# The last group of a load: one transfer of 128 partitions, or one of 64 and eight of 8

## The chip, the cores and the metric

The kernel runs on the 8 NeuronCores of one Trainium2 chip, each with its own share of the rows and no exchange between them. The metric is the device time of the slowest core in microseconds (us). Five engines of a core work side by side: TensorE (PE, matrix products and transposes), VectorE (DVE), ScalarE (ACT), GpSimd (POOL) and SyncE (SP), which here issues all DMA transfers. The transfers themselves are carried out by 16 DMA engines of the core.

## The reference

The input `x` has shape (2, 128, 256, 256). It is normalized in 32 groups of 8 channels, with mean and variance over a whole image; then a banded attention with 4 heads runs along the third axis, and its result is added to `x`:

```python
g = v.reshape(B, H, W, 32, C // 32)
m, s = mean(g, (1, 2, 4)), var(g, (1, 2, 4))
n = (g - m) / sqrt(s + 1e-5)
qkv = n.reshape(B * T, F, C) @ w_in.T + b_in
scores = einsum('bhid,bhjd->bhij', q, k) / sqrt(64)
attn = softmax(where(abs(i - j) <= 16, scores, -inf))
y = einsum('bhij,bhjd->bhid', attn, v) @ w_out.T + b_out
return x + y
```

The point that matters here: no core can start its first product before it has the statistics of its whole image, and so has read all of it, although it computes only a quarter of the image's rows.

## The kernel before

Four cores share an image. Each gets its own 32 rows (`x_own`) and the image's other 96 rows (`x_rest`), the latter for the statistics alone. All are loaded through `stat_ring`, a ring of three slots of 4 MB.

The load stage has units of falling size. The own rows come first (two units of 4 MB, line 375 on); TensorE transposes them and ScalarE keeps them. Then come units of `x_rest`, 4 MB at first and 2 MB at the end (`TAIL`). Their statistics are taken in place, by VectorE (`take_stats`, line 1025) and with ScalarE's help (`sum_stats`, line 768). The last 6 MB are 12 groups of 512 KB, called quads (`QUADS`, line 28). A quad is 128 rows of 4 KB, one for each partition. It goes another way: TensorE transposes it in 8 steps of 128 x 128 into two halves of PSUM (`turn_quad`, line 497), and one statistics instruction for each half reads it there, on VectorE (`take_half`, line 1033) or for some on ScalarE (line 783). The halves go round in four banks of PSUM, so a half waits for the statistics of the half four places before it. The last two quads are all VectorE's.

SP issues every load in the order of the program: the units, the 12 quads (line 387), and behind them the weights and constants: the first part of `w_in`, `w_out`, `b_in`, the rest of `w_in`, the mask and `b_out` (lines 390 to 395). Each transfer adds to a semaphore as its parts arrive, 16 when it is complete. For each quad there is one semaphore, and TensorE waits until it has 16:

```python
pe.wait_ge(quad_in[q], 16)
```

After the last quad's statistics VectorE combines all sums (`finish`, lines 1055 to 1082), and gets mean and inverse deviation. With these ScalarE and VectorE scale the weights, and TensorE starts the first projection (`project_first`). In between TensorE folds the bias in with `w_out` and `b_in` (`carry_bias`). From there on 16 pairs of rows run through projections, scores, weighting and output; in that stage TensorE is the busy engine.

Of the kernel before, what the change touches and what calls it, by code (L numbers as in the profile page):

```python
# [14 lines left out]
P = 128  # L15
# [12 lines left out]
QUADS = 12  # L28
# [22 lines left out]


def banded_attention(nc, x_own, x_rest, w_in_t, w_out_t, b_in_c, b_out_r, mask_d, unit_mine_d, _, out):

    OWN, SEQ, C = x_own.shape
# [32 lines left out]
    def source(u):  # L88


        if u < own_units:

            tokens = own_flat[P * WHOLE * u:P * WHOLE * (u + 1)]
            return tokens.rearrange("(n p j) c -> p n (j c)", p=P, j=TT)
        first = P * (sum(UNITS[:u]) - sum(UNITS[:own_units]))
        tokens = rest_flat[first:first + P * UNITS[u]]
        return tokens.rearrange("(p j) c -> p (j c)", p=P)

    def quad_source(q):

        first = P * (sum(UNITS[own_units:]) + TT * q)
        return rest_flat[first:first + P * TT].rearrange("(p j) c -> p (j c)", p=P)

    with ExitStack() as ctx:
# [6 lines left out]
        def sem(name):  # L111
            return ctx.enter_context(nc.semaphore(name))
# [56 lines left out]
        def place(u):  # L169

            return sum(UNITS[:u]) // WHOLE, sum(UNITS[:u]) % WHOLE

        def slot(u):
            n, start = place(u)
            return stat_ring[:, n % SLOTS, C * start:C * (start + UNITS[u])].rearrange("p (j c) -> p j c", c=C)

        def landing(u):

            if u < own_units:
                return slot(u).rearrange("p (n j) c -> p n (j c)", j=TT)  # L180
            return slot(u).rearrange("p j c -> p (j c)")

        def quad_place(q):
            return (sum(UNITS) + TT * q) // WHOLE, (sum(UNITS) + TT * q) % WHOLE

        def quad(q):
            n, start = quad_place(q)
            return stat_ring[:, n % SLOTS, C * start:C * (start + TT)]
# [30 lines left out]
        quad_in = [sem(f"quad_in{i}") for i in range(QUADS)]  # L219
# [82 lines left out]
        def piece_in(piece):  # L302

            if piece >= WHOLES:
                return small_in[piece - WHOLES], 16
            return stat_in[piece % SLOTS], 16 * (piece // SLOTS + 1)
# [25 lines left out]
        def residual_of(t):  # L332

            return x_raw[:, t].rearrange("p k (r c) -> p (k r) c", c=C)
# [6 lines left out]
        def summed_before(piece):  # L341

            return sum(helped.stop - helped.start for _, helped in map(groups_of, range(own_units, piece)))

        def is_act(q, k):

            return k == KH - 1 and q in BY_ACT
# [3 lines left out]
        def taken_before(half):  # L351

            return sum(not is_act(*h) for h in HALVES[:half])

        def half_bank(half):
            return ring[:, half % (2 * KH)]
# [8 lines left out]
        @block.sync  # L365
        def _(sp):
            def wait_for_slot(before):
                if before >= 0:

                    sp.wait_ge(stat_taken, before + 1)  # L370
                    if before < own_units:
                        sp.wait_ge(x_turned, KH * PAIRS_OF_UNIT * (before + 1))
                    else:
                        sp.wait_ge(lane_summed, 2 * summed_before(before + 1))

            def load_stat(u):
                wait_for_slot(place(u)[0] - SLOTS)
                sp.dma_start(landing(u), source(u)).then_inc(piece_in(u)[0], 16)

            load_stat(0)  # L380
            sp.dma_start(unit_mine[:], unit_mine_d).then_inc(first_in, 16)
            for u in range(1, len(UNITS)):
                load_stat(u)
            for q in range(QUADS):
                if quad_place(q)[1] == 0:
                    wait_for_slot(quad_place(q)[0] - SLOTS)
                sp.dma_start(quad(q), quad_source(q)).then_inc(quad_in[q], 16)  # L387

            w_in_rows = w_in_t.rearrange("(k p) n -> p k n", p=P)
            sp.dma_start(w_in[:, :, W_PARTS[0]], w_in_rows[:, :, W_PARTS[0]]).then_inc(w_in_in[0], 16)  # L390
            for dst, src in ((w_out[:], w_out_t.rearrange("(k p) n -> p k n", p=P)), (b_in[:], b_in_c)):
                sp.dma_start(dst, src).then_inc(late_in, 16)
            sp.dma_start(w_in[:, :, C:W3], w_in_rows[:, :, C:W3]).then_inc(w_in_in[1], 16)
            sp.dma_start(mask[:], mask_d).then_inc(mask_in, 16)
            sp.dma_start(b_out[:], b_out_r).then_inc(b_out_in, 16)

            def load_residual(t):

                sp.wait_ge(xlo_made, t + 1)
                if t >= 2:  # L400

                    sp.wait_ge(res_made, t - 1)
                sp.dma_start(residual_of(t), x_pairs[:, t]).then_inc(residual_in[t % 2], 16)

            def store(t):
                sp.wait_ge(y_kept, TOGETHER * (t + 1))
                sp.dma_start(out_pairs[:, t], residual_of(t)).then_inc(y_out, 16)

            for t in range(LAST):
                load_residual(t)  # L410
                if t == LAST - 1:
                    load_residual(LAST)
                if t >= 2:
                    store(t - 2)

            def store_rows(t, rows):
                sp.dma_start(out_pairs[:, t, rows], residual_of(t)[:, rows]).then_inc(y_out, 16)

            ROW = TT // 2
            for u in range(TOGETHER):  # L420
                sp.wait_ge(y_added, u + 1)
                store_rows(LAST - 2, slice(ROW * u, ROW * (u + 1)))
            kept = TOGETHER * (LAST - 2)
            for u in range(TOGETHER):
                sp.wait_ge(y_kept, kept + u + 1)
                store_rows(LAST - 1, slice(ROW * u, ROW * (u + 1)))
            for n, rows in enumerate((slice(0, ROW), slice(ROW, ROW + 1), slice(ROW + 1, TT))):
                sp.wait_ge(y_kept, kept + TOGETHER + n + 1)
                store_rows(LAST, rows)

            sp.wait_ge(y_out, 16 * (LAST - 2 + 2 * TOGETHER + 3))

        @block.tensor
        def _(pe):
# [47 lines left out]

            def turn_quad(q):

                pe.wait_ge(quad_in[q], 16)
                for k in range(KH):
                    half = KH * q + k
                    before = half - 2 * KH
                    if before >= 0 and is_act(*HALVES[before]):

                        pe.wait_ge(turned_summed, 2 * (BY_ACT.index(before // KH) + 1))
                    elif before >= 0:

                        pe.wait_ge(turned_taken, taken_before(before) + 1)
                    for j in range(TT):
                        first = C * j + P * k
                        last = pe.transpose(half_bank(half)[:, P * j:P * (j + 1)], quad(q)[:, first:first + P], unit)
                    last.then_inc(half_turned, 1)
# [249 lines left out]
        def _(act):  # L748
# [7 lines left out]
            def sum_stats(piece):  # L756

                u = piece
                _, helped = groups_of(piece)
                act.wait_ge(*piece_in(piece))  # L760
                for g in range(helped.start, helped.stop):
                    first = GS * g
                    for n, function in enumerate((ACT.Identity, ACT.Square)):

                        done = 2 * (summed_before(piece) + g - helped.start) + n
                        if done >= 3:
                            act.wait_ge(lane_summed, done - 2)
                        act.activation(trash(done)[:, 0:UNITS[u] * GS].rearrange("p (j c) -> p j c", c=GS),  # L768
                                       slot(piece)[:, :, first:first + GS], function, bias=minus_first[:, g:g + 1],
                                       accum_out=lane_sum[:, n, u - own_units, g:g + 1]).then_inc(lane_summed, 1)  # L770
# [506 lines left out]
def build_program(arrays, rows, seq, channels):  # L1277
    nc = bass.Bass("TRN2", target_bir_lowering=False)
    args = [nc.dram_tensor(f"in_{n}", a.shape, mybir.dt.from_np(a.dtype), kind="ExternalInput").ap()
            for n, a in arrays.items()]  # L1280
    out = nc.dram_tensor("out", [rows, seq, channels], F32, kind="ExternalOutput").ap()
    banded_attention(nc, *args, out)
    return nc
# [30 lines left out]
```

## Time and profile before

| | us |
|---|---|
| median of 3 runs | 372.07 (371.6 to 373.37) |
| the profiled execution | 372.81 |
| its span on the slowest core, core 1 | 371.3 |
| spans of the 8 cores | 369.2 to 371.3 |

The span is the time from a core's first instruction to its last; the rest of the execution's time lies around it. Busy shares of the span on core 1 are PE 84%, DVE 74%, ACT 55% and POOL 39%. In the chain of work that ended last PE has 64%, DMA 16% and DVE 5%. A row of a timeline or a group of instructions names line, engine, operation and tiles, with the idle time before it and what ended that idle time in square brackets. A wait for several things is put down to the one that came last by the profile; where the engine named had long been done, it was another, often a DMA.

### The profile page before, as it was taken

The page shows a single profiled execution, that of the slowest core. Times are in us where ns is not written, and L with a number is a line of the kernel's source. Part 1 is how long each engine was busy: PE and PEld are TensorE (multiplying, and loading weights), DVE is VectorE, ACT ScalarE, POOL GpSimd, SP SyncE. Part 2 cuts the span into 40 slices and gives each one's busy share as a digit, 9 for nine tenths or more (in the row PEclk, how much of TensorE's full clock was granted, in tenths as well). Part 3 has the DMA queues.
Part 4 walks back from the last instruction along what each step waited for, and adds up shares of the span by engine and source line. Part 5 has one row for each costly group of instructions (what it writes and reads, how often), then busy time and mean ns, then how long its engine had stood idle before and what let it go on. Part 6 is the DMA issues. An engine that isn't in the chain of part 4 may idle for free.

```text
span 371.3 us, 11063 instructions; the slowest of 8 cores (369.2 to 371.3 us)
## 1 busy us (share of the span) xinstructions
PE 311.0 (84%) x4370; PEld 265.6 (72%) x4370; DVE 275.7 (74%) x522; ACT 202.7 (55%) x425; POOL 144.1 (39%) x111
## 2 busy tenths in 40 slices
PE   0086635137979999999999999999999999999997
PEld 0074434125967778988889888898888988889886
DVE  0097668599777898877686876868768687788895
ACT  0099999698437556365362643626346173460660
POOL 1010010010013997827447283562936639253011
PEclk9999975556798999999999999999999999999999
DMA  7999999999980310404133040441404314061006
GB/s 188 324 342 362 342 332 346 316 331 333 333 264 19 101 58 2 104 14 116 45 72 98 20 116 25 93 90 28 115 4 114 77 42 114 3 171 56 7 4 171
DMA packets 23075, 52.82 MB, mean 142 GB/s; under 512 B 1136, under 2 KB 18288, under 8 KB 22256
## 3 DMA queue, kind: packets, MB, share of 16 engines
q1 hardware_dynamic: 23024, 52.12, 46.8%
q8 instruction: 35, 0.57, 0.7%
q14 instruction: 16, 0.13, 0.2%
HBM read 43.72 MB, written 8.39 MB: 140 GB/s over the span
## 4 chain that ended last, share of the span: by engine, by line
PE 64%; DMA 16%; issue 8%; DVE 5%; SPq 3%; ACT 3%; DVEq 0%; ACTq 0%
PE ring L436 44%; DMA stat_ring<-in_x_rest 11%; PE ps_y L436 11%; PE ps_o L436 8%; DMA unit_mine<-in_unit 5%; SPq L387 3%; PE ring L453 1%; ACT x_raw L752 1%; ACT w_lo L768 1%; DVE prob L1208 1%; DVE v_sb L1169 1%; DVE total L1204 1%; DVE probT L1215 0%; DVE peak L1133 0%; DVE score L1128 0%
## 5 line engine op out<-in xcount | busy, mean ns | idle before, releaser
L436 PE MATMUL ring<-xT,w_hi 128*128 128x512 f32 x384 | 122.5, 403 | 0.2 <-DVE v_sb L1169 0.2
L436 PEld LDWEIGHTS ring<-xT,w_hi 128*128 128x128 f32 x384 | 70.1, 189 | 20.9 <-issue 4.8
L1025 DVE BATCH_NORM_STATS2 lane_stat<-stat_ring 128x6 f32<-128x256 f32 (+1 forms) x214 | 60.1, 365 | 33.0 <-DMA stat_ring<-in_x_own 20.3
L436 PE MATMUL ring<-xT,w_lo 128*128 128x512 f32 x192 | 75.0, 397 | 0.0
L956 POOL TENSOR_TENSOR xT<-x_centred,xT 128x1024 fp32r<-128x1024 f32 x15 | 35.9, 2396 | 79.7 <-ACT xT L793 79.1
L848 ACT ACTIVATE oT<-ps_o 128x1024 fp32r<-128x1024 f32 x14 | 14.4, 1028 | 81.3 <-PE ps_o L436 81.3
L952 POOL TENSOR_SCALAR x_centred<-x_raw,neg_mean 128x512 f32<-128x512 f32 x30 | 54.7, 1830 | 5.6 <-DVE xT L1099 5.6
L819 ACT ACTIVATE q_apart<-ring,bq 64x512 f32<-64x512 f32 x62 | 42.1, 681 | 2.1 <-PE ring L436 1.4
L453 PE MATMUL ring<-unit_mine,stat_ring 128*128 128x128 f32 x128 | 20.9, 301 | 25.9 <-DMA unit_mine<-in_unit 18.8
L436 PE MATMUL ps_y<-wo_hi,oT 128*128 128x256 f32 x224 | 42.6, 282 | 0.0
L436 PEld LDWEIGHTS ring<-xT,w_lo 128*128 128x128 f32 x192 | 36.1, 188 | 8.8 <-issue 0.3
L768 ACT ACTIVATE w_lo<-stat_ring,minus_first 128x256 fp32r<-128x256 f32 (+1 forms) x84 | 37.4, 447 | 5.3 <-DMA stat_ring<-in_x_rest 5.1
L943 POOL TENSOR_TENSOR x_raw<-x_raw,b_out 128x1024 f32<-128x1024 f32 x16 | 38.3, 2398 | 4.5 <-DMA x_raw<-in_x_own 4.4
L453 PEld LDWEIGHTS ring<-unit_mine,stat_ring 128*128 128x128 f32 x128 | 15.5, 155 | 31.0 <-issue 31.0
L436 PEld LDWEIGHTS ps_y<-wo_hi,oT 128*128 128x128 f32 x224 | 35.6, 189 | 0.7
L793 ACT ACTIVATE xT<-x_raw,neg_mean 128x512 fp32r<-128x512 f32 x32 | 21.4, 715 | 25.4 <-PE ring L436 25.4
L436 PE MATMUL ring<-k_sb,q_apart 128*64 128x64 f32 x1024 | 33.4, 224 | 0.0
L436 PE MATMUL ps_o<-probT,v_sb 32*64 32x64 f32 (+1 forms) x1992 | 32.7, 219 | 0.7 <-DVE probT L1215 0.7
L436 PEld LDWEIGHTS ring<-k_sb,q_apart 128*64 128x64 f32 x1024 | 31.2, 138 | 2.9 <-issue 1.1
L436 PEld LDWEIGHTS ps_o<-probT,v_sb 32*64 32x64 f32 x1992 | 30.5, 133 | 2.2 <-issue 1.2
L436 PE MATMUL ps_y<-wo_lo,oT 128*128 128x256 f32 x112 | 31.7, 283 | 0.0
L1120 DVE TENSOR_TENSOR score<-ring,mask 128x1024 f32<-128x1024 f32 x14 | 17.1, 1223 | 17.1 <-PE ring L436 17.1
(123 smaller groups left out, 449.7 us busy)
## 6 DMA issues: line engine op xcount, KB each, us to landing
stat_ring<-in_x_rest SPq DMA_DIRECT2D x3, 4096.0 KB, 24.3
stat_ring<-in_x_own SPq DMA_DIRECT2D x2, 4096.0 KB, 22.6
x_raw<-in_x_own SPq DMA_DIRECT2D x16, 512.0 KB, 6.3
out<-x_raw SPq DMA_DIRECT2D x13, 512.0 KB
stat_ring<-in_x_rest SPq DMA_DIRECT2D x3, 2048.0 KB, 22.2
stat_ring<-in_x_rest SPq DMA_DIRECT2D x12, 512.0 KB, 22.5
out<-x_raw SPq DMA_DIRECT2D x5, 256.0 KB
w_in<-in_w_in_t SPq DMA_DIRECT2D x1, 512.0 KB, 13.7
```

The costliest lines, as they stand in the source:

```text
L387: sp.dma_start(quad(q), quad_source(q)).then_inc(quad_in[q], 16)
L436: return pe.matmul(o, l, r, start=start, stop=stop)
L453: last = pe.transpose(ring[:, done % (2 * KH), P * j:P * (j + 1)], slot(piece)[:, TT * pair + j, P * k:P * (k + 1)], unit)
L768: act.activation(trash(done)[:, 0:UNITS[u] * GS].rearrange("p (j c) -> p j c", c=GS), slot(piece)[:, :, first:first + GS], function, bias= ...
L793: last = act.activation(xT[:, t % 2, 0, k, HALO:HALO + RING], x_raw[:, t, k], ACT.Identity, bias=neg_mean[:, k:k + 1])
L819: last = act.activation(q_apart[lanes, m, :, e], ring[lanes, QV.start + m].rearrange("p (a b) -> p a b", b=QB), ACT.Identity, bias=bq[lane ...
L848: act.activation(heads_out(t)[:, 0], ps_o[:], ACT.Identity).then_inc(ohi_made, 1)
L943: pool.tensor_tensor(residual_of(t), residual_of(t), b_out[:].unsqueeze(1).broadcast_to([P, TT, C]), ALU.add).then_inc(res_made, 1)
L952: last = pool.tensor_scalar(x_centred[:, k], x_raw[:, t, k], neg_mean[:, k:k + 1], None, ALU.add)
L956: pool.tensor_tensor(xT[:, h, 1, :, tokens], x_centred[:], xT[:, h, 0, :, tokens].bitcast(F32), ALU.subtract).then_inc(xlo_made, 1)
L1025: last = dve.bn_stats(lane_stat[:, u, g].rearrange("p e s -> p (e s)"), slot(piece)[:, :, first:first + GS])
L1120: dve.tensor_tensor(score[:], ring[:, KS].rearrange("p s (a b) -> p (s a) b", b=KB), mask[:].rearrange("p (a b) -> p a b", b=KB), ALU.add) ...
```

## The change

The transfer of the last quad is cut by partitions: one transfer of partitions 64 to 127, then eight of 8 partitions each for 0 to 63, all on the same semaphore. TensorE waits for nine times 16. The other 11 quads stay as they are.

```diff
+        def quad_rows(q):
+            if q < QUADS - 1:
+                return [slice(0, P)]
+            return [slice(P // 2, P)] + [slice(n, n + 8) for n in range(0, P // 2, 8)]
...
-                sp.dma_start(quad(q), quad_source(q)).then_inc(quad_in[q], 16)
+                for rows in quad_rows(q):
+                    sp.dma_start(quad(q)[rows], quad_source(q)[rows]).then_inc(quad_in[q], 16)
...
-                pe.wait_ge(quad_in[q], 16)
+                pe.wait_ge(quad_in[q], 16 * len(quad_rows(q)))
```

## Rows read from the trace of the kernel before

**Rows 1.** The comparison of cores: span, mean granted clock of TensorE.
```profile
core 0: 371.1 us, clock 0.945
core 1: 371.3 us, clock 0.935
core 2: 369.6 us, clock 0.949
```

**Rows 2.** The 40 slices of core 1: mean busy share of the DMA engines, tenths.
```profile
DMA  7999999999980310404133040441404314061006
```

**Rows 3.** Chain of waits, cores 1 (two rows), 0 and 2: start, length, what.
```profile
89.40 19.25 DMA stat_ring<-in_x_rest
108.89 0.64 PE ring L497 x4
...
108.79 0.64 PE ring L497 x4
...
107.39 0.64 PE ring L497 x4
```

**Rows 4.** Timeline of TensorE, core 1: start, length, instruction, idle time before.
```profile
105.04 1.06 PE L497 MATMUL ring<-unit_mine,stat_ring 128*128 128x128 f32 x8 [0.25 <-DMA stat_ring<-in_x_rest]
106.91 1.06 PE L497 MATMUL ring<-unit_mine,stat_ring 128*128 128x128 f32 x8 [0.80 <-DMA stat_ring<-in_x_rest]
108.89 1.06 PE L497 MATMUL ring<-unit_mine,stat_ring 128*128 128x128 f32 x8 [0.92 <-DMA stat_ring<-in_x_rest]
```

**Rows 5.** Timeline of VectorE, last two groups: core 1, then core 0.
```profile
107.64 1.30 DVE L1033 BATCH_NORM_STATS2 lane_turned<-ring 128x6 f32<-128x512 f32 x2 [1.17 <-PE ring L497]
109.63 1.29 DVE L1033 BATCH_NORM_STATS2 lane_turned<-ring 128x6 f32<-128x512 f32 x2 [0.69 <-PE ring L497]
...
107.89 1.30 DVE L1033 BATCH_NORM_STATS2 lane_turned<-ring 128x6 f32<-128x512 f32 x2 [1.00 <-PE ring L497]
109.52 1.29 DVE L1033 BATCH_NORM_STATS2 lane_turned<-ring 128x6 f32<-128x512 f32 x2 [0.33 <-PE ring L497]
```

**Rows 6.** DMA view of core 1, 92 to 98 us: packets, queue's share.
```profile
DMA packets 527, 1.93 MB, mean 322 GB/s; under 512 B 59, under 2 KB 59, under 8 KB 525
...
q1 hardware_dynamic: 525, 1.91, 99.3%
```

**Rows 7.** Table by stretches, core 1: last two columns are DMA share, GB/s.
```profile
108.00:109.00 1.00, 0.11 (x1) 0.14 (x2) 0.94 (x2) 0.00 (x0) 0.00 (x0) 1.00 0.85 305
109.00:110.00 1.00, 1.00 (x11) 1.00 (x10) 0.37 (x1) 0.00 (x0) 0.00 (x0) 1.00 0.54 201
...
111.00:112.00 1.00, 0.75 (x5) 0.72 (x5) 0.33 (x2) 0.00 (x0) 0.96 (x1) 0.87 0.14 52
112.00:113.00 1.00, 1.00 (x4) 0.82 (x4) 0.60 (x4) 0.00 (x0) 0.85 (x1) 0.50 0.07 25
```

**Rows 8.** Timeline of SP's issues, core 1: start, length, transfers.
```profile
66.73 23.96 SPq L387 DMA_DIRECT2D stat_ring<-in_x_rest  x12
...
95.10 2.58 SPq L392 DMA_DIRECT2D b_in<-in_b_in_c  x1
97.72 0.76 SPq L393 DMA_DIRECT2D w_in<-in_w_in_t  x1
```

**Rows 9.** Instructions of line 387: ns min/median/max of the issue.
```profile
L387 SPq DMA_DIRECT2D stat_ring<-in_x_rest x12: 327/570/6738, 66.7 to 89.4; - x12
```

**Rows 10.** DMA issues of the page: KB, median us from issue to landing.
```profile
w_in<-in_w_in_t SPq DMA_DIRECT2D x1, 512.0 KB, 13.7
...
b_in<-in_b_in_c SPq DMA_DIRECT2D x1, 3.0 KB, 15.2
```

**Rows 11.** Timeline of core 1: first uses of b_in and of w_in's rest.
```profile
111.91 2.06 PE L436 MATMUL ps_y<-w_out,b_in 128*128 128x256 f32 x4
...
114.48 1.69 ACT L802 ACTIVATE w_hi<-w_in,rough 128x256 fp32r<-128x256 f32 x4
```

## The prediction, made before the result was known

> **What bounds the kernel now.** I read four views, from the whole to the place of the change. The comparison of cores comes first, because the metric is the slowest core: cores 1 and 0 end at 371.3 and 371.1 us, core 2 at 369.6 [rows 1]. The 40 slices come next: the DMA row is full up to about 110 us and mostly empty behind it [rows 2]. So the kernel has a load stage that the transfers set, and a compute stage that they don't. The reader is to look where the first goes over into the second.
>
> The chain of waits shows that place. On core 1 it runs through one DMA, issued at 89.40 and landed 19.25 us later, at 108.65; 0.24 us on, the transposes of the last group start at 108.89 [rows 3]. On cores 0 and 2 they start at 108.79 and 107.39. Subtracted from the spans [rows 1] that leaves 262.4, 262.3 and 262.2 us: the whole rest of the kernel hangs behind these transposes at a fixed length. A core that gets them 1 us later ends 1 us later.
>
> How much is there to win? The timeline of TensorE has the transposes of the last three groups starting at 105.04, 106.91 and 108.89, each after a wait for the DMA [rows 4]. VectorE takes two statistics of each group, and its rows set the limit: ahead of the last pair it was idle for 0.69 us on core 1 and 0.33 us on core 0 [rows 5], since it was still busy with the pair before. Those idle times are all that an earlier last group can give back. Core 1 could end at 371.3 - 0.69 = 370.6, core 0 at 371.1 - 0.33 = 370.8. The slowest core would go from 371.3 to 370.8: at most 0.5 us faster, however early the last group lands. The group before it stands ahead of the change in SP's queue, so its time stays.
>
> **The change, part by part.**
>
> *What moves.* The last group is 128 rows of 4 KB, one for each partition, over 16 DMA engines: 8 rows each. Afterwards 64 rows go in one transfer, 4 for each engine, and 64 in eight transfers of 8 rows. Eight rows can keep no more than eight engines busy. If it is the same eight every time, these get 4 + 8 = 12 rows and the other eight get 4. Nothing is computed differently, and the bytes are the same.
>
> *What a row costs.* In the window from 92 to 98 us there are 525 packets on SP's queue, 59 of them small, so 466 rows of 4 KB; they took 99.3% of 16 engines in 6 us, 95.3 engine-us, or 0.20 us a row [rows 6]. On the engine that lands last the groups follow each other by 1.87 and 1.98 us [rows 4], 0.24 us a row. Four rows less on an engine are 0.8 to 1.0 us gained there, four more the same lost.
>
> *Which engine lands last?* Every transfer of the load stage is shared alike, yet the engines run dry at different times: the mean share of 16 is 0.85 in 108 to 109, 0.54 in the next microsecond, 0.14 in 111 to 112, and 0.07, about one engine of 16, in 112 to 113 [rows 7]. So half the engines are done some 2 to 3 us ahead of the last one. No row gives an engine its number, so whether the laggard is among those that get 4 rows or those that get 12 is open. If it gets 4, it lands 4 x 0.24 = 0.97 us sooner; those that get 12 end 0.8 later than they did, and with the second-latest engine some 1 us behind the last (0.14 of 16 is about two engines) the landing moves by a few tenths up to 0.97. VectorE caps that at 0.5 on the slowest core. Bounds 0 and -0.5; I take -0.3, a little above the middle, as one of the engines with 12 rows may well be a slow one.
>
> The Trainium skill (DMA: Bandwidth & Descriptors, "Why a DMA increments its semaphore by 16 and not by 1") says that the number of engines is the largest up to 16 that divides the slowest dimension, and that a transfer issued from SP takes the lowest-numbered ones: eight rows would always use the same eight engines. No row here shows it, as every transfer before has 128 partitions.
>
> *Eight more completions.* Each small transfer ends in a small packet on each engine that it uses. Lower bound 0; upper bound, if one took as long as the mean packet (95.3 / 525 = 0.18 us), 8 x 0.18 = 1.5 us on the eight engines. I take 0, the nearest row being the window's own, where 59 of them lie among rows that move at 322 GB/s; the 1.5 is kept for the top of the range.
>
> *SP's queue.* Eight more issues of at least 0.33 us [rows 9] are 2.6 us, all at the end of a line in which SP is held up anyway: 12 groups took 23.96 us to issue [rows 8] and land some 19 us later. The added time at SP is hidden by this backlog. What is queued behind is moved: the first part of w_in, w_out, b_in, the rest of w_in, the mask, b_out. The tightest is b_in: issued at 95.10, landed 15.2 later, at 110.3 [rows 8, 10]; TensorE uses it at 111.91 [rows 11], 1.6 us on. The rest of w_in lands at 97.72 + 13.7 = 111.4 and ScalarE uses it at 114.48. I cost these at nothing, as they arrive when the bytes ahead of them have gone through; the bytes ahead shift by four rows, 0.8 us, which is inside 1.6 even when the last group is 0.5 sooner.
>
> *The wait.* TensorE waits for nine completions in place of one, in the same instruction; the transposes of that group alone stand behind it, as before.
>
> **The sum.** Of the profiled execution's 372.81 us, 371.3 are span and 1.5 lie around it. It goes to 371.0 in span, 372.5 in all. That execution was 0.74 above the median of the runs, 372.07, from which -0.3 leads to 371.8 us.
>
> **The rivals.**
>
> *The laggard is among the twelve.* Then four more rows at 0.24 us come on top of the landing that sets the end: +0.97 us, paid in full, as no idle time of VectorE takes it up: 373.0. For it: the rows don't tell the engines apart, so half of the laggards would be there, and with two late cores one is enough. Against it: the slices of rows 7 show few late engines, and a late one among the other eight is relieved. It decides from the first such engine on core 0 or 1.
>
> *Half the paths.* Rows of 64 neighbouring partitions are written at one time, and eight at a time behind them; if neighbours share a way into the memory, both parts run at half speed. At the window's 322 GB/s [rows 6] 512 KB are 1.63 us, doubled +1.6: 373.7. For it: nothing in the trace, as each transfer there spans all partitions. Against it: engines that are 2 to 3 us apart are seldom in the same piece. It decides once the eight engines walk through the pieces in step. The Trainium skill (SBUF — State Buffer, "Door 1: The DMA port swizzle") has partitions 0 to 63 on 8 of 16 ports, a 64-partition transfer at little more than half the rate of 128, and two halves issued together hardly faster than one; by that this rival is the result. No run here has yet shown it.
>
> *b_in comes late.* If the 2.6 us at SP pass through to the landing, b_in arrives at 112.9, 1.0 behind its use: 373.1 if the matrix work behind it moves in full. Against it: the backlog.
>
> *The eight transfers don't stay on eight engines.* Then every engine keeps its 8 rows, and the time stays at 372.1.
>
> **How the numbers follow.** Laggard relieved, 371.8: 0.44, because the limit at VectorE makes small gains of large ones and any balance short of the rivals ends here. Laggard among the twelve, 373.0: 0.30. Half the paths, 373.7: 0.16. b_in late, 373.1: 0.04. Nothing moves, 372.1: 0.06. The likeliest case alone reaches from 371.0 to 372.5 (its bounds, with the 0.5 by which the shown runs differ below and about the median). The range goes from 370.9 to 374.1: below, the full 0.5 and the same scatter; above, half the paths and a part of the small packets. Measurement can tell a change from none from about 0.5% on, 1.86 us. Faster than 370.2 needs more than VectorE's limit allows: 0.04. Slower than 373.9 needs the second rival with a surcharge, or the first with small packets: 0.13. Between: 0.83.
>
> **What would show it.** After the change the same chain should run through the last group's DMA, with the transposes' start moved by less than 1 us on cores 0 and 1. Idle ahead of the last pair on VectorE under 0.3 us means relieved; more than 0.7 means a rival. In the window 108 to 114 the share should fall more evenly if the laggard was relieved. If the wait before w_out's product on TensorE grows, it is b_in. The prediction is wrong if the span of the slowest core falls by more than 0.5 us with VectorE's rows unchanged, or if cores that landed early before now end last.

## The result, and the profile after

The changed kernel takes 377.06 us in the median (375.63 to 377.28), against 371.84 for the kernel before beside it: a ratio of 1.0125, interval 1.0098 to 1.0151. It is 5.2 us slower, where I had said no change at 371.8, and it lies above the top of the range, 374.1. The profiled execution took 376.86.

The comparison of cores, with span and mean granted clock:

```profile
core 0: 373.6 us, clock 0.935
core 1: 373.7 us, clock 0.936
...
core 4: 374.9 us, clock 0.939
...
core 7: 375.2 us, clock 0.936
```

Cores 0 and 1, which were last [rows 1], lose 2.4 to 2.5 us. Core 7, at 369.2 us one of the early ones, loses 6.0 and now sets the time. The loss on an early core is the larger one, so no late engine that cores 0 and 1 alone have can be all of it.

The chain of waits of core 7 (start, length, what) shows where the load stage ends:

```profile
95.09 14.29 DMA stat_ring<-in_x_rest
109.38 0.24 issue
109.62 1.94 PE ring L504 x8
111.56 2.37 PE ps_o L443 x12
113.93 3.17 PE ps_y L443 x7
```

L504 is L497 of before and L443 is L436: lines have moved down by seven. The place is the one that the prediction named, the last group's DMA and then its transposes [rows 3]. The landing is at 109.38; before, it was at 106.34 on this core. The eight transposes take 1.94 us; before, 1.06 [rows 4]. The same chain of before, core 7:

```profile
87.55 18.79 DMA stat_ring<-in_x_rest
106.34 0.24 issue
```

To see how the loss is shared out, I took from the traces of both kernels, on every core, the last completion of the group (its landing), the start of the first score on VectorE, the first and the last score instruction of full size (128x1024), and the end. The means of the eight cores differ as follows: landing 107.02 to 109.36 us, +2.34; from landing to first score 17.27 to 18.60, +1.33; from there to the first full score 12.65 to 12.95, +0.30; from the first full score to the last, called the long stage below, 202.82 to 203.30, +0.48; what is left -0.10. That is 4.35 us of span: a little over half is lateness, and 2.0 us is a slower rest ("the rest" below is the time from the landing to the end).

**The transfers.** The timeline of SP's issues, core 1, is the same up to the last group, and 5.3 us longer with its eight added issues (29.24 for 23.96 [rows 8]):

```profile
66.80 29.24 SPq L394 DMA_DIRECT2D stat_ring<-in_x_rest  x20
...
97.58 2.16 SPq L399 DMA_DIRECT2D b_in<-in_b_in_c  x1
```

The DMA view of core 1 from 92 to 98 us, packets and the queue's share, is as before too (527 packets, 322 GB/s, 99.3% [rows 6]):

```profile
DMA packets 536, 1.95 MB, mean 326 GB/s; under 512 B 63, under 2 KB 63, under 8 KB 534
...
q1 hardware_dynamic: 534, 1.93, 98.3%
```

It differs from 104 to 108 us, where the last two groups are written. The same view of core 7, before and then after:

```profile
DMA packets 880, 1.04 MB, mean 260 GB/s; under 512 B 188, under 2 KB 674, under 8 KB 880
...
q1 hardware_dynamic: 880, 1.04, 88.3%
```

```profile
DMA packets 716, 0.99 MB, mean 247 GB/s; under 512 B 174, under 2 KB 500, under 8 KB 716
...
q1 hardware_dynamic: 716, 0.99, 105.2%
```

The share says how long packets were under way on the 16 engines: 88.3% of 64 engine-us for 1.04 MB is 54 engine-us a MB, and 105.2% for 0.99 MB is 68. Each byte takes a quarter longer. It is not the cut group's rows alone: from 104 to 108 us the median 4 KB row of all cores takes 233 ns where before it was 159, and the rows of 1 KB and 2 KB, which belong to the weights queued behind, go from 46 to 68 ns and from 84 to 120.

**TensorE's clock.** The table by stretches of core 7 (the last three columns are granted clock, DMA share, GB/s), first of before and then of after:

```profile
108.00:110.00 2.00, 1.50 (x11) 1.35 (x11) 1.17 (x5) 0.00 (x0) 1.27 (x1) 1.00 0.86 322
110.00:112.00 2.00, 1.44 (x7) 0.92 (x7) 1.21 (x8) 1.27 (x3) 0.54 (x1) 1.00 0.24 87
...
114.00:118.00 4.00, 4.00 (x18) 2.92 (x16) 3.57 (x8) 3.54 (x6) 1.95 (x2) 1.00 0.14 15
```

```profile
108.00:110.00 2.00, 0.38 (x2) 0.41 (x3) 0.81 (x2) 0.00 (x0) 0.00 (x0) 0.69 0.94 315
110.00:112.00 2.00, 2.00 (x12) 2.00 (x11) 1.03 (x2) 0.00 (x0) 0.00 (x0) 0.50 0.46 173
...
114.00:118.00 4.00, 4.00 (x10) 3.16 (x11) 2.79 (x14) 3.00 (x8) 0.29 (x1) 0.50 0.00 0
```

The second column is TensorE's busy time. After, TensorE is busy for 0.38 us of 108 to 110, its granted clock falls from 1.00 to 0.50 (from 2.4 to 1.2 GHz), and it stays there to 118 through work that nothing hides. In the mean of the eight cores, 7.6 us of the 30 behind the landing run at half clock, where before it was 0.9.

**VectorE and GpSimd.** On cores 4 to 7 a second thing happens. The timeline of VectorE on core 4 after, the first scores (start, length, instruction):

```profile
127.78 0.69 DVE L1135 TENSOR_TENSOR score<-ring,mask 128x512 f32<-128x512 f32 x1 [0.67 <-PE ring L443]
128.57 0.69 DVE L1140 TENSOR_REDUCE peak<-score 128x8 f32<-128x512 f32 x1
129.36 2.90 DVE L1147 TENSOR_TENSOR score<-score,peak 128x512 f32<-128x512 f32 x1
```

and GpSimd's at the same time:

```profile
129.35 2.37 POOL L963 TENSOR_TENSOR xT<-x_centred,xT 128x1024 fp32r<-128x1024 f32 x1 [0.21 <-POOL x_centred L959]
```

The lowering of the scores by their peak takes 2.90 us. On the same core of before it starts ahead of GpSimd's instruction, and takes 0.69:

```profile
125.32 0.69 DVE L1140 TENSOR_TENSOR score<-score,peak 128x512 f32<-128x512 f32 x1
...
125.90 2.42 POOL L956 TENSOR_TENSOR xT<-x_centred,xT 128x1024 fp32r<-128x1024 f32 x1 [0.21 <-POOL x_centred L952]
```

After, GpSimd started 0.01 us earlier, and VectorE finished 0.54 us behind GpSimd's end at 131.72. The Trainium skill (SBUF — State Buffer, "Who interferes with whom") has the two engines share one pair of ports under an exclusive lock, which a VectorE instruction with two inputs in SBUF, the core's on-chip memory, needs when GpSimd reads there too; whoever is first holds it for its whole instruction. These rows agree.

### The profile page after: what moved, and what is told of

It is laid out like the page before. It is cut to its first block, busy times and chain, and to the rows that moved or that the text cites. A ratio compares the mean times of both kernels' runs of the same rounds, so it can differ in the third digit from the quotient of the medians.

```text
span 375.2 us, 11071 instructions; the slowest of 8 cores (373.3 to 375.2 us)
## 1 busy us (share of the span) xinstructions
PE 311.5 (83%) x4370; PEld 265.4 (71%) x4370; DVE 275.7 (73%) x522; ACT 202.6 (54%) x425; POOL 144.2 (38%) x111
## 4 chain that ended last, share of the span: by engine, by line
PE 68%; DMA 14%; issue 7%; SPq 5%; DVE 3%; ACT 2%; DVEq 0%; ACTq 0%
PE ring L443 47%; PE ps_y L443 11%; DMA stat_ring<-in_x_rest 10%; PE ps_o L443 9%; DMA unit_mine<-in_unit 5%; SPq L394 5%; PE ring L460 2%; ACT w_lo L775 1%; ACT x_raw L759 1%; DVE score L1147 1%; PE ring L504 1%; DVE score L1135 0%; DVE score L1157 0%; DVE v_sb L1176 0%; DVE peak L1162 0%
## 5 line engine op out<-in xcount | busy, mean ns | idle before, releaser
L443 PE MATMUL ring<-xT,w_hi 128*128 128x512 f32 x384 | 123.5, 406 | 2.3 <-DVE score L1135 2.2
L443 PEld LDWEIGHTS ring<-xT,w_hi 128*128 128x128 f32 x384 | 70.7, 190 | 23.4 <-issue 7.1
L443 PE MATMUL ring<-xT,w_lo 128*128 128x512 f32 x192 | 74.9, 396 | 0.0
L443 PE MATMUL ps_y<-wo_hi,oT 128*128 128x256 f32 x224 | 42.6, 282 | 0.0
L443 PEld LDWEIGHTS ring<-xT,w_lo 128*128 128x128 f32 x192 | 36.1, 188 | 8.5
L443 PEld LDWEIGHTS ps_y<-wo_hi,oT 128*128 128x128 f32 x224 | 35.6, 189 | 0.7
L443 PE MATMUL ring<-k_sb,q_apart 128*64 128x64 f32 x1024 | 33.4, 224 | 0.0
L443 PEld LDWEIGHTS ring<-k_sb,q_apart 128*64 128x64 f32 x1024 | 31.2, 138 | 2.9 <-issue 1.1
L443 PE MATMUL ps_o<-probT,v_sb 32*64 32x64 f32 (+1 forms) x1992 | 32.7, 219 | 0.0
L443 PE MATMUL ps_y<-wo_lo,oT 128*128 128x256 f32 x112 | 31.7, 283 | 0.0
L443 PEld LDWEIGHTS ps_o<-probT,v_sb 32*64 32x64 f32 x1992 | 30.5, 133 | 1.5 <-issue 0.4
```

The lines of the kernel that those rows point to most:

```text
L443: return pe.matmul(o, l, r, start=start, stop=stop)
```

## The experiments

Theories at the start: one, each transfer that holds to one half of the partitions goes through half of the ways into the memory; two, eight more transfers cost in their completions; three, engines that get 12 rows in place of 8 set the end. Then whether the 2.0 us behind the landing follow from lateness, and by what. The ratios are to the kernel before on the same chip; landings are means over the eight cores, first of the group before the last, then of the last (before: 105.28 and 107.02). Medians of 4 KB rows are over all cores, from 104 to 108 us.

**Two halves, and no small pieces.**

```diff
-            return [slice(P // 2, P)] + [slice(n, n + 8) for n in range(0, P // 2, 8)]
+            return [slice(P // 2, P), slice(0, P // 2)]
```

> The last group goes in two transfers of 64 partitions each; all 16 engines keep 8 rows, and there are two completions in place of nine. Theory 1 (neighbouring partitions share a way into the memory, so that any transfer over less than 128 partitions is slow): the last landing stays near that of the changed kernel, 109 to 109.7 us against 106.3 to 108.65 before, and the time stays above 375. Theory 2 (each of the small transfers has a cost of its own at its completion): with two completions the landing returns to 106.5 to 108.7 and the time to 372 to 372.5. Theory 3 (twelve rows on eight engines are too many): the same as theory 2, since the rows are even again. A result between, some 373.5 to 374.5, says that the halves carry a part.

Measured: 1.0117 (1.0068 to 1.0165), landings 107.68 and 109.78. The whole loss is there with two transfers, 4 rows on each engine in each, and no small one. The eight small transfers aren't needed for it. The group ahead in the queue, whole and issued first, lands 2.4 us later.

**The pieces of 8, with partitions 4 apart.**

```diff
-            return [slice(P // 2, P)] + [slice(n, n + 8) for n in range(0, P // 2, 8)]
+            return [slice(P // 2, P)] + [slice(b + n, b + 32, 4) for b in (0, 32) for n in range(4)]
```

> As the changed kernel, but each of the eight small transfers takes eight partitions that lie 4 apart instead of eight neighbours; number, size and engines of the transfers stay. Theory 1 (neighbours share a way): the small transfers take less than half of the 0.6 us a piece that they took, the last one lands near 107 to 107.5 in place of 109 to 109.7, and the time falls to 372 to 373.5. Theories 2 (cost of each completion) and 3 (twelve rows on eight engines): the same landing and the same time as the changed kernel, 376 to 377.

Measured: 1.0105 (1.0069 to 1.0142), landings 107.05 and 109.65, median 4 KB row 229 ns where the change has 233. Which partitions of a half stand together in a piece makes no difference; what I had expected of the first theory for this run was missed. The pieces still hold to the lower half.

**Even and odd partitions.** The run that decides: two transfers of 64 partitions again, each across the whole memory.

```diff
-            return [slice(P // 2, P)] + [slice(n, n + 8) for n in range(0, P // 2, 8)]
+            return [slice(n, P, 2) for n in range(2)]
```

> The last group goes in two transfers of 64 partitions again, but as the even and the odd ones, so that each spans all 128 neighbourhoods. If the loss comes from each transfer holding to one half of the partitions: group before lands at 105.3 us in the mean of the cores and the last at 107.0 to 107.5, rows of 4 KB stay near 160 ns, the time within 0.3% of before. If it comes from cutting the group into two transfers: as with two halves, landings at 107.7 and 109.8, ratio 1.010 to 1.013.

Measured: 1.003 (1.0008 to 1.0052), landings 104.78 and 106.70, median 4 KB row 159 ns. The DMA view of core 7 from 104 to 108 us, for the two halves and then for even and odd:

```profile
q1 hardware_dynamic: 727, 0.90, 101.6%
```

```profile
q1 hardware_dynamic: 805, 1.13, 87.5%
```

That is 72 engine-us a MB against 50. Same sizes, same number of transfers, as many rows on each engine: what differs is which partitions a transfer holds, and the loss of transfer time is gone. So cutting a group in two costs nothing in transfer; holding each part to one half costs all of it. The 0.3% that stays is not explained by transfers; in the profiled execution seven cores have a rest of 262.3 to 262.9 us behind the landing, as before, and core 6 alone has 264.8, with the clock at half for 6.8 us.

The Trainium skill (SBUF — State Buffer, "Door 1: The DMA port swizzle") has 16 ports, 8 for the partitions 0 to 63 and the other 8 for 64 to 127. The halves against even and odd agree with it. In all of these runs the rows of `x` that a transfer reads change with the partitions that it writes, so the runs alone do not tell the reading side from the writing side.

**Four quarters.**

```diff
-            return [slice(P // 2, P)] + [slice(n, n + 8) for n in range(0, P // 2, 8)]
+            return [slice(n, n + P // 4) for n in range(0, P, P // 4)]
```

> The last group in four transfers of 32 neighbouring partitions: each holds to a quarter of the partitions. If neighbourhood is what slows the transfers, the quarter is worse than the half: 4 KB rows of the stretch over 300 ns in the median, group before at 107.5 us or later, last landing 110.5 or later. If a half was as bad as it gets: 107.7 and 109.8, as with two halves. If the number of transfers alone counts, which the even and odd halves speak against: 0.7 us for each added one.

Measured: 377.36 us in one execution, landings 108.07 and 110.38; the median 4 KB row takes 299 ns, with two halves 293. The last landing and the rows stayed just short of the 110.5 us and the 300 ns that I had put down for worse than a half: a quarter is about as bad as a half. By the Trainium skill (the same section), partitions 0 to 31 and 32 to 63 lie on the same 8 ports, so that 64 partitions go hardly faster than 32; the rows agree, and my expectation had left that out.

**Probes for the laggard.** The kernel before, with two tiny loads (of 8 and of 16 partitions) behind the last group. Where an engine works its queue in order, its part of a probe lands behind its last row of the group.

```diff
+            sp.dma_start(probe[0:8, 0], b_in_c[0:8]).then_inc(probe_in[0], 16)
+            sp.dma_start(probe[:, 1], b_in_c[0:16]).then_inc(probe_in[1], 16)
...
+            for n in range(2):
+                sp.wait_ge(probe_in[n], 16)
```

> The kernel before, with two probes of a few hundred bytes behind the last group on the same queue: one of 8 partitions, one of 16. Each probe lands when the last of its engines has done all that is queued ahead. If the engines that an 8-partition transfer uses hold the laggard, the first probe lands with the last group or later (106.3 to 108.7); if the laggard is among the other eight, as the case that was forecast assumed, the first probe lands 1 us or more ahead of the last group and only the second one behind it. The time should stay within 0.5 us of the kernel before.

Measured: the load of 8 has eight completions, and one more update at its issue (core 0 at 92.89 us); as SP's wait for 16 ends, that one must bring the other eight counts. Its last completion follows the last group's landing by 0.2 us on every one of the eight cores, on core 0 at 109.11 behind 108.90. So the slowest engine is one of the eight that a load of 8 partitions uses, on all cores. If every load of 8 goes to the same eight, these are the engines with 12 rows in the changed kernel; no row gives an engine its number, but here and in the next run a load of 8 holds the slowest engine on every core. The Trainium skill (DMA: Bandwidth & Descriptors, "Why a DMA increments its semaphore by 16 and not by 1") has the sequencer write the counts of the engines that aren't used at once; the counts here agree.

**Which of the eight.** The same with loads of 7 and 8 partitions.

> The kernel before with two small loads behind the last group, of 7 and then of 8 partitions. The eight engines that a load of 8 takes held the slowest engine on all eight cores. If that engine is the eighth of them, the load of 7 lands early (by the next slowest, 0.4 to 1.8 us ahead of the last group) and the load of 8 lands 0.2 us behind the last group; if it is one of the first seven, both land behind the last group.

Measured: on seven cores the load of 7 also lands about 0.2 us behind the last group (core 1: 108.31 behind 108.13). On core 3 it lands 0.13 ahead, and only the load of 8 lands behind. So on seven of the eight cores the slowest engine is one of those that a load of 7 partitions uses.

**The change's sizes, spread.** The 64 odd partitions in one transfer, and eight of 8 partitions that are 16 apart.

```diff
-            return [slice(P // 2, P)] + [slice(n, n + 8) for n in range(0, P // 2, 8)]
+            return [slice(1, P, 2)] + [slice(n, P, 16) for n in range(0, 16, 2)]
```

> The changed kernel's own sizes (one transfer of 64 partitions, eight of 8 partitions), with the 64 the odd partitions and each piece of 8 spread over all 128 (16 apart). If the halves are the cause, what is left is the rows: the probe showed the slowest engine among the eight that write the small pieces, so it writes 12 rows of the group and not 8: four more at 0.24 us, last landing 1.0 us later than before (mean 108.0), ratio 1.002 to 1.004. If eight small transfers cost by themselves (their completions, their issues), or the halves don't matter: ratio 1.008 or more.

Measured: 1.0123 (1.0105 to 1.014), landings 105.18 and 108.49. The group before is back at its time. The last group is 1.47 us late, where four more rows on the laggard were to give 1.0. On core 7, 4 KB rows still reach 287 ns in the mean in one microsecond (106 to 107, 15 rows); the median of all cores is 169. The time, though, didn't fall: in the profiled execution all eight cores have 6.8 us or more at half clock, and the rest is 264.87 us against 262.76 before and 264.77 with the change. By the Trainium skill's map of ports (the section named above), partitions 16 apart lie on 4 of the 16 ports, which would leave these pieces narrow too; no run here separates that from the 12 rows.

**A whole group that is late.** The kernel before, with 768 KB of weights and mask issued ahead of the last group.

```diff
+                if q == QUADS - 1:
+                    sp.dma_start(w_in[:, :, C:W3], w_in_rows[:, :, C:W3]).then_inc(w_in_in[1], 16)
+                    sp.dma_start(mask[:], mask_d).then_inc(mask_in, 16)
                 sp.dma_start(quad(q), quad_source(q)).then_inc(quad_in[q], 16)
...
-            sp.dma_start(w_in[:, :, C:W3], w_in_rows[:, :, C:W3]).then_inc(w_in_in[1], 16)
-            sp.dma_start(mask[:], mask_d).then_inc(mask_in, 16)
```

> The kernel before, with 768 KB (the rest of w_in, and mask) issued ahead of the last group, which stays whole: the group is late by about 2.5 us and nothing else of its transfer changes. If the granted clock and the collision on VectorE and GpSimd are consequences of lateness: the clock falls to half behind the wait on several cores, the span without the landing is 264 to 265.5 us, and the time rises by 3.5 to 5 us (ratio 1.009 to 1.013). If they come from the small transfers themselves: span without the landing stays at 262.8 and the time rises by 2.5 us alone (1.007).

Measured: 1.0171 (1.0152 to 1.0189), landings 105.68 and 110.25. The rest is 265.50, 9.2 us of it at half clock, and the slowest lowering of the scores takes up to 2.90 us on a core. Its chain of waits on core 7:

```profile
110.15 0.24 issue
110.39 1.94 PE ring L498 x8
112.32 2.37 PE ps_o L437 x12
```

The lengths are those of the changed kernel, 1.94 and 2.37, without a single cut transfer. So a late group is enough to bring a slow rest. But it does not always bring it: behind the two halves, the pieces 4 apart and the four quarters, which all land later than the change, the mean rest is 263.71, 263.50 and 263.73, and core 5 of the two halves, with its landing at 111.66, has 262.76.

The rest goes with the clock. On the 64 cores of the eight kernels up to here that add no probe (before, the change, and the six that move or cut the group), 20 cores have under 0.6 us at half clock in the 30 us behind the landing; their rest is 262.3 to 263.1, with landings anywhere from 105.65 to 111.66. Where it is 6.8 us or more, the rest is 263.3 to 264.8 on 13 cores with a first lowering of 0.69 us, and 264.7 to 266.3 on 22 cores with a slowed one. Nine lie between. So lateness is paid in the landing, and the rest is paid where TensorE loses its clock.

**Idle matmuls to hold the clock.** The changed kernel with two idle matmuls ahead of the last group but one, and four ahead of the last.

```diff
+                if q >= QUADS - 2:
+                    keep_warm((2, 4)[q - QUADS + 2])
                 turn_quad(q)
```

> The changed kernel, with two matrix products on constant data ahead of the transposes of the last group but one and four ahead of those of the last, in time in which TensorE waits for the DMA anyway. Theory of the clock (the later landing leaves TensorE idle, the granted clock falls to half until about 117 us, and the rest of the loss follows from that, VectorE's long score step on four cores included): the granted clock is 1.0 from 100 to 118 us, the score step of line 1147 on cores 4 to 7 returns from 2.3 to 2.9 us to 0.7, the spans return to the landing plus about 262.5 us, and the time falls by 2 to 3.5 us to 373.5 to 375. Theory of the landing alone (all of the loss is the later transfer): the time stays at 376 to 377.

Measured: 1.0111 (1.008 to 1.0143). The clock holds, at 0.4 us of half clock behind the landing; from landing to first score it takes 17.26 us as before, and no lowering is slowed. But the long stage takes 204.5 us for 202.8. In its chain, core 4, TensorE has gaps of its own:

```profile
300.51 0.24 issue
...
316.31 0.48 issue
...
332.47 1.03 issue
```

So I ran the same six on the kernel before, where nothing is late:

> The kernel before with the same six idle matmuls added (two ahead of the last group but one, four ahead of the last): nothing is late in it. If added instructions cost the steady stage by themselves: first to last whole score 204 to 205 us instead of 202.8, span behind the landing 264 to 265, ratio 1.004 to 1.006. If not: 202.8 and a ratio of 1.000, within 0.002.

Measured: 1.0052 (1.0033 to 1.0071); that stage takes 204.49 us, the landings are 105.85 and 107.54. So with six more instructions on TensorE, 30 us ahead of it, the long stage is 1.7 us longer though next to nothing is late. It need not be the matmuls: in the two probe kernels, which add nothing to TensorE's list, the same stage takes 201.9 to 204.2 us from core to core, with waits of the same kind on the slow ones (before, 202.8 to 202.9 on all). Why is open.

**The same six, moved.** Six of the twelve idle matmuls that stand ahead of the first turned group are taken from there, so that none is added.

```diff
-WARM_END, EVEN_UP, WARM_BEFORE = 3, 15, 12
+WARM_END, EVEN_UP, WARM_BEFORE = 3, 15, 6
...
+                if q >= QUADS - 2:
+                    keep_warm((2, 4)[q - QUADS + 2])
```

> The changed kernel, with six of the twelve idle matmuls that stand ahead of the first turned group moved behind it: two ahead of the last group but one, four ahead of the last. No instruction is added. If the halved clock and the collision are the other half of the loss, and the extra instructions ate the gain in the run before: last landing 109.4 in the mean, landing to first score 17.3 us, first lowering of the scores 0.69 us, rest behind the landing 262.8; what is left is the lateness of 2.3 us, ratio 1.005 to 1.007. If something else in the changed kernel slows the steady stage: rest 264.5 again, ratio 1.010 or more.

Measured: 1.0083 (1.0055 to 1.0111). The table by stretches of core 4, first the changed kernel, then this one:

```profile
108.00:112.00 4.00, 2.08 (x15) 2.11 (x16) 2.06 (x4) 0.00 (x0) 0.00 (x0) 0.87 0.60 207
112.00:118.00 6.00, 6.00 (x18) 5.02 (x19) 3.79 (x17) 3.65 (x9) 1.80 (x1) 0.52 0.02 8
```

```profile
108.00:112.00 4.00, 2.89 (x20) 2.29 (x20) 1.35 (x4) 1.26 (x4) 0.65 (x3) 1.00 0.80 261
112.00:118.00 6.00, 4.93 (x27) 3.53 (x26) 4.00 (x17) 2.60 (x7) 1.80 (x1) 1.00 0.05 18
```

The clock is 1.00 in both stretches, and the first lowering on core 4 is back:

```profile
129.84 0.69 DVE L1149 TENSOR_TENSOR score<-score,peak 128x512 f32<-128x512 f32 x1
```

The rest is 262.64 us in the mean, as before (262.76), and the long stage 202.81. The landing was 110.21 in this execution, 3.2 us later than before, and the span is 3.1 us longer: with the clock held, lateness is paid one for one and nothing else. The ratio lies above the 1.005 to 1.007 that I had expected, since the landing was later than the 109.4 that I had put in. The loss is smaller than the change's, though the intervals overlap; the even and odd halves lose least of all the cut versions, and none beat the kernel before.

## Why the prediction was wrong

The sum had one term, -0.3 us for a slowest engine that is relieved. In its place the runs show +2.34 us at the landing and +2.0 us in the rest, from two steps that failed: the group before the last and the transfers in flight were taken as untouched, and the rest as fixed.

**The end of the load stage: held in place, failed in length.** The last group's DMA ends the stage: its transposes start about 0.24 us behind its landing on every core. (On cores 0, 2 and 6 VectorE's statistic of the group before ends at nearly the same time, and the chain of waits is put down to that.) But "a core that gets them 1 us later ends 1 us later" failed. The rest was the same on three cores [rows 1, 3] because all three were on time alike; I took a length that three rows shared for one that can't change. It grew by 2.0 us, since TensorE lost half its clock behind the wait, on all eight cores of this execution, and since on four of them a lowering came behind GpSimd's start. The moved idle matmuls, which take both away at a landing that is even later, show it; with the clock held, 1 us later is 1 us. No term of the sum, and no rival, had it.

**"Its time stays", of the group before: failed.** It stands ahead in SP's queue, but 16 engines don't end it together. Rows 7 show them 2 to 3 us apart, and I read that myself: by these rows, engines that were ahead could write the cut transfers while others were still at the whole group. It landed at 106.58 for 105.28, and with two halves at 107.68.

**What moves: held in its count, failed in the choice.** A load of 8 partitions does have eight completions, and nothing speaks against the same eight engines each time, with 12 rows. I took the laggard to be among the others and gave 0.44 to a relief; the probes show it among the eight on all eight cores. That was open in the trace, and by my own argument, that of two late cores one is enough, the loss was the likelier half. The rival priced it at 0.97 us; the spread pieces land 1.47 late, narrow pieces included.

**The cost of a row: held until the cut.** From 92 to 98 us, where I took it [rows 6], it is unchanged. From 104 to 108 us, a row takes 233 ns in the median for 159.

**Eight more completions, SP's queue, the wait: held.** A 4-byte completion takes 9 ns in the median ahead of the slow stretch and 12 in it, so eight are about 0.1 us. SP's list grew by 5.3 us, not 2.6, yet b_in is not waited for: ps_y follows ps_o in the chain with no wait between them, on core 7 as on core 1.

**The rival "half the paths": right in its mechanism, and mis-sized twice.** It had 0.16. Against it I put that engines 2 to 3 us apart are seldom in the same piece, and that it decides once the eight engines walk through the pieces in step. The pieces don't matter: 64 neighbouring partitions in one transfer are enough, whatever the step of the engines, as the two halves show. Its price was 1.6 us for the last group alone; the landing moved by 2.34, as the group before lands 1.30 later and the last one follows it 1.04 later than it did, and the rest put 2.0 on top. With both terms the 373.7 of the rival would have been 371.84 + 4.35, 376.2. The two profiled executions differ by 4.05 us (376.86 and 372.81), the medians by 5.2; that difference is not explained by the traces. The Trainium skill's rule on ports that was cited with it pointed the right way, and I let a guess at timing outweigh it.

**What would show it.** I had written that the prediction is wrong if cores that landed early before now end last. Core 7 does. VectorE's idle time ahead of a statistic of the last group, 0.98 us on core 1 after against 0.69 before [rows 5], is past the mark of 0.7 that meant a rival:

```profile
111.04 0.70 DVE L1040 BATCH_NORM_STATS2 lane_turned<-ring 128x6 f32<-128x512 f32 x1 [0.98 <-PE ring L504]
```

**The rivals b_in late and pieces not on eight engines** fell: see above.

## What to carry to other kernels

Cut a transfer so that each part still spans all partitions (every second one, not one half); a part that holds to one half slows whatever is in flight beside it, the whole transfers queued ahead included. Before calling a change to a last transfer free, price its lateness on the engine that waits: read the granted clock of the stretch behind the wait, and which engine's instruction comes first where two of them take turns. A rest that has the same length on several cores is a fact of those cores at that time, not a constant.

## What the hardware showed that I had not expected

How late the group is does not set what is lost behind it. A landing 1.5 us late (pieces spread) cost 2.1 us more in the rest, 2.3 us (the change) cost 2.0, and 2.8 us (two halves) cost 0.95. Core by core the cost is there or not with TensorE's clock: on core 6 of the even and odd run a landing 1.86 us behind the group before was followed by 6.8 us of half clock, and on core 2, with 2.47, by none. What decides it on a core is not shown.

With six short matmuls added to TensorE, a stage that begins some 30 us later took 1.7 us longer of 202.8, in waits that end in nothing but the issue of its own instructions; moving six from one place to another cost nothing. Two tiny loads added to SP's list brought waits of the same kind on some cores. The cause is open.

Whole transfers are slowed by a half in flight beside them. The group ahead lands 1.3 us later with the change and 2.4 with two halves, and the median 4 KB row goes from 159 to 293 ns with two halves and 299 with four quarters; with even and odd partitions it stays at 159.
